# Four-bit feed-forward stage, first batch: the gate's last group read out of its bank by ScalarE and added by GpSimd

## The edit

In the first batch's eleven steps VectorE no longer adds bank 3 of the gate. ScalarE scales it into a new tile `gate_last`, after `even` and ahead of `high`, and GpSimd adds that tile in a second addition. The other three batches are left as they are.

```diff
+        gate_last = m.sbuf("gate_last", [P, 2, S])
...
+        def odds(n, g):
+            return n + 1 if n < NI else NI + 2 * (n - NI) + g // 2 + 1
...
@@ gpsimd
-                pool.wait_ge(gate_odd, 2 * n + 2)
-                pool.tensor_tensor(gate[:, n % 2, 0], gate[:, n % 2, 0], gate[:, n % 2, 1], ALU.add).then_inc(gate_summed, 1)
+                pool.wait_ge(gate_odd, odds(n, 3))
+                pool.wait_ge(gate_even, 2 * n + 2)
+                if n < NI:
+                    pool.tensor_tensor(gate[:, n % 2, 0], gate[:, n % 2, 0], gate[:, n % 2, 1], ALU.add).then_inc(gate_part, 1)
+                    pool.wait_ge(gate_part, n + 1)
+                    pool.wait_ge(gate_last_ready, n + 1)
+                    pool.tensor_tensor(gate[:, n % 2, 0], gate[:, n % 2, 0], gate_last[:, n % 2], ALU.add).then_inc(gate_summed, 1)
+                else:
+                    pool.tensor_tensor(gate[:, n % 2, 0], gate[:, n % 2, 0], gate[:, n % 2, 1], ALU.add).then_inc(gate_summed, 1)
...
@@ scalar
+            def last_part(n):
+                if n >= 2:
+                    act.wait_ge(h_ready, n - 1)
+                act.wait_ge(gate_ready, NG * n + NG)
+                act.activation(gate_last[:, n % 2], banks[4 + NG - 1][:], ACT.Copy, scale=scale(n, NG - 1, 0)).then_inc(gate_last_ready, 1)
...
                 even(n, 0)
                 even(n, 2)
+                if n < NI:
+                    last_part(n)
                 if n:
                     high(n - 1)
...
@@ vector
                 odd(n, 1)
-                odd(n, 3)
+                if n >= NI:
+                    odd(n, 3)
...
@@ tensor
                     if half:
-                        pe.wait_ge(*((gate_odd, 2 * n + g // 2 + 1) if g % 2 else (gate_even, 2 * n + g // 2 + 1)))
+                        if n < NI and g == NG - 1:
+                            pe.wait_ge(gate_last_ready, n + 1)
+                        else:
+                            pe.wait_ge(*((gate_odd, odds(n, g)) if g % 2 else (gate_even, 2 * n + g // 2 + 1)))
```

More of the change, by code:

```diff
@@ L2900, in fp4_ffn @@
             m.sem(n) for n in ("gate_ready", "gate_even", "gate_odd", "gate_summed", "silu_ready"))
+        gate_last_ready, gate_part = m.sem("gate_last_ready"), m.sem("gate_part")
         up_ready, up_first, up_rest = (m.sem(n) for n in ("up_ready", "up_first", "up_rest"))
```

## The program it belongs to

```python
w_gu = _dequant_fp4(gate_up_packed, gate_up_scales, 128)   # one scale per output and group of 128 inputs
w_down = _dequant_fp4(down_packed, down_scales, 128)
gate_up = jnp.einsum('bsh,oh->bso', x, w_gu)
gate, up = (gate_up[..., :I], gate_up[..., I:])            # I = 1408
h = jax.nn.silu(gate) * up
y = jnp.einsum('bsi,hi->bsh', h, w_down)
rms = jnp.sqrt(jnp.mean(y * y, axis=-1, keepdims=True) + EPS)
x = _layernorm(x + y / rms)
```

## The kernel as it stood

| what | value |
|---|---|
| time, median of 3 runs | 1638.34 us (1638.16 to 1638.59) |
| profiled execution: its own time, its span | 1640.29 us, 1638.4 us |
| first batch, 1345 to 1355 us: busy of 10 us | PE 9.20, DVE 9.35, ACT 4.98, POOL 6.60 |
| first batch, 1355 to 1365 us: busy of 10 us | PE 9.60, DVE 9.48, ACT 6.28, POOL 7.92 |
| third batch, 1480 to 1550 us: busy of 70 us | PE 69.30, DVE 47.54, ACT 38.23, POOL 39.74 |
| granted TensorE clock in all of these | 1.00 |

### One profiled run, no edit

The page is one execution under the profiler, slowest core; times in us unless marked ns, Lnnn a source line. Parts: engine busy times, 40 slices in busy tenths (PEclk is TensorE's granted clock), DMA queues, the critical chain, the costliest instruction groups (busy, mean ns, idle before and its releaser), DMA issues. The chain is left out here.

```text
span 1638.4 us, 25233 instructions
## 1 busy us (share of the span) xinstructions
PE 1540.7 (94%) x8092; PEld 1096.1 (67%) x8092; DVE 1277.9 (78%) x2303; ACT 956.1 (58%) x1997; POOL 762.0 (47%) x730
## 2 busy tenths in 40 slices
PE   8999999999977999999888999999899999999996
PEld 5788886666634566666666767676467767777774
DVE  6467666778989999997678687887779999767573
ACT  3212325888877676677566665766535555555544
POOL 5043356878732544552533233232144266656564
PEclk9999999999999999999998999999999999999998
DMA  7200017643120000003322122222143100000000
GB/s 231 78 1 26 1 52 199 194 146 113 54 78 1 1 1 1 1 1 83 113 78 75 43 78 60 58 78 74 57 130 90 46 1 1 8 20 26 1 26 26
DMA packets 67142, 96.20 MB, mean 59 GB/s; under 512 B 11972, under 2 KB 28868, under 8 KB 67012
## 3 DMA queue, kind: packets, MB, share of 16 engines
q1 hardware_dynamic: 60340, 81.73, 16.3%
q0 software_dynamic: 6144, 12.60, 3.0%
q10 hardware_dynamic: 528, 0.26, 0.1%
HBM read 56.80 MB, written 4.19 MB: 37 GB/s over the span
## 5 line engine op out<-in xcount | busy, mean ns | idle before, releaser
L1952 ACT ACTIVATE causal_probs<-bank,causal_neg 128x512 f32<-128x512 f32 (+3 forms) x256 | 134.6, 531 | 129.1 <-DVE causal_neg L2047 104.4
L3227 PE MATMUL bank<-fp_xT,fp_weights_values 128*128 128x512 f32 x704 | 187.8, 403 | 7.7 <-DVE fp_gate L3121 5.1
L3227 PEld LDWEIGHTS bank<-fp_xT,fp_weights_values 128*128 128x128 f32 x704 | 128.2, 188 | 55.3 <-DVE fp_gate L3121 12.3
L1219 POOL DMA_DIRECT2D causal_qS<-causal_qk x96 | 48.7, 514 | 186.8 <-DVE causal_qk L1211 153.7
L3254 PE MATMUL bank<-fp_wd,fp_hT 128*128 128x512 f32 x528 | 133.8, 394 | 1.4 <-POOL fp_hT L2944 1.1
L3130 DVE SCALAR_TENSOR_TENSOR fp_up<-bank,fp_weights_scales,fp_up 128x512 f32<-128x512 f32 x132 | 99.1, 751 | 45.0 <-ACT fp_up L3013 37.5
L3254 PEld LDWEIGHTS bank<-fp_wd,fp_hT 128*128 128x128 f32 x528 | 98.5, 188 | 25.8 <-issue 3.4
L1650 PE MATMUL bank<-weights_raw,ternary_qT 128*128 128x512 bf16 x448 | 106.9, 386 | 5.4 <-DVE ternary_z L1491 5.4
L1278 POOL TENSOR_TENSOR ternary_z<-ternary_z 128x1024 f32<-128x1024 f32 x16 | 38.8, 2424 | 152.1 <-DVE ternary_z L1491 142.9
L357 POOL TENSOR_TENSOR rope_qk<-rope_rot 128x512 f32<-128x512 f32 x32 | 42.9, 1342 | 142.6 <-DVE rope_rot L460 141.0
L906 DVE TENSOR_REDUCE heads_neg<-bank 128x1 f32<-128x512 f32 x128 | 86.0, 675 | 29.6 <-PE bank L965 29.5
(11 more groups left out here) (294 smaller groups left out, 4273.1 us busy)
## 6 DMA issues: line engine op xcount, KB each, us to landing
pairs_xd<-X SPq DMA_DIRECT2D x64, 128.0 KB, 2.6
pairs_cd<-in_ctx SPq DMA_DIRECT2D x64, 128.0 KB, 2.7
causal_qS<-causal_qk SPq DMA_DIRECT2D x96, 64.0 KB, 2.7
causal_qS<-causal_qk POOLq DMA_DIRECT2D x96, 64.0 KB, 2.5
causal_kS<-causal_qk SPq DMA_DIRECT2D x96, 64.0 KB, 2.6
causal_kS<-causal_qk POOLq DMA_DIRECT2D x96, 64.0 KB, 2.5
X<-in_x SPq DMA_DIRECT2D x4, 1024.0 KB, 7.8
heads_cT<-in_ctxT SPq DMA_DIRECT2D x4, 1024.0 KB, 5.6
```

Source lines behind the costliest of these rows:

```text
L1952: act.activation(probs_of(i)[:, h + one], view[:, one], ACT.Exp, bias=neg[:, G % 2, at:at + 1], accum_out=total[:, G % 2, at:at + 1]).then ...
L3227: last = pe.matmul(banks[4 + g][:], values[:, g, n % NI, of], xT[:, part, g], start=part == 0, stop=part == 1)
```

## Expected

In the first batch a GpSimd-ScalarE loop, almost as long as VectorE's work, was taken as the bound: 8 us more less 2 us gave 1638.3 + 6 = 1644.3 us, range 1639.5 to 1649; afterwards TensorE limits and nothing returns.

## Timing with the edit

The edit cost 0.56% of the run time.

The changed kernel takes 1646.83 us (median of 5 runs, 1645.24 to 1649.02) against 1638.34 us before: ratio 1.0056, 95% interval 1.0043 to 1.0069. It is slower by about 8.5 us.

A forecast was written before the change was run, and what follows sets the result against it.

The forecast's parts named there:

- VectorE is nearly full, but GpSimd's loop is almost as long, so the gain is capped and the addition is paid.: First batch: the GpSimd-ScalarE loop waits for VectorE only 0.56 us, the most regained; a second GpSimd addition adds 1.30 us.
- Were VectorE alone the limit, each step would shorten by the 0.70 us of the addition.: First batch: removing one of VectorE's two gate additions saves about 0.70 of 1.40 us per 7.18 us step, if VectorE alone limits.
- The rival forecast of 1632 us: First batch: double buffers absorb GpSimd's lag and VectorE paces; ten steps less 0.65 us each; faster by over 0.2%: chance 0.12.
- A step in which ScalarE does not sort the next batch's input costs about 0.7 us more.: First batch, three or four steps: high waits for GpSimd's product rather than the copies, so each costs about 0.7 us more.
- A step with a sort costs 1.4 us more.: First batch, four steps: 7.18 - 0.56 + 1.35 + 0.65 = 8.6 us each, 1.4 us more.
- The extra ScalarE copy: First batch, steps with a sort: one more ScalarE copy lengthens the loop by about 0.65 us, half of 1.26.
- The wait given back: First batch, GpSimd-ScalarE loop: its wait for VectorE, at most 0.56 us a step, is regained by the change.
- Steps 0 to 3 and slack between GpSimd and TensorE take 2 us off.: First batch's start: fewer weight splits, VectorE's shorter work may give 0.5 us a step; with slack used once, 2 us off.
- Steps 4 to 11 were put at +8 us: First batch: four steps with a sort and three or four without one together cost 8 us more.

## Looking back

### Why the prediction was right, and where a term was off

A step of the first batch makes one gate and up and unpacks one slice of the down weights. Before the change, GpSimd did four operations in such a step, 5.10 us, then waited 2.08 us for ScalarE's high part of the next slice, ahead of its split, which writes that slice's low part. The change gave it a fifth, of 1.29 us and about 0.1 us more for the wait on the first sum. That is the main cause of the 8.5 us: with this addition alone left out, and all else of the change kept, the kernel took 1638.3 us, 0.9998 of the time before.

- *VectorE is nearly full, but GpSimd's loop is almost as long, so the gain is capped and the addition is paid.* Right. A step grew from 7.17 to 8.25 us, and GpSimd's part of it from 5.10 to 6.50 us. With VectorE's cuts of the down weights left out of both kernels the change still cost 8.5 us by the medians, though VectorE then stood idle for 3.4 us of a step of 8.11 us; so it does not depend on how full VectorE is.
- *Were VectorE alone the limit, each step would shorten by the 0.70 us of the addition.* Not borne out. With the addition gone from VectorE and nothing added on GpSimd, the step stayed at 7.19 us. The deleted addition had run in the time in which TensorE refills a bank for up; VectorE's wait for that bank went from 0.24 to 0.89 us. GpSimd's round, 5.10 us and a gap of 2.08 us, was unchanged as well, and which of the two withheld the gain is open. The rival forecast of 1632 us built on this term and fell with it.
- *A step in which ScalarE does not sort the next batch's input costs about 0.7 us more.* Too small: 1.08 us. ScalarE's wait for VectorE was taken to vanish (0.56 us in the row that the forecast used; 0.70 us in a step without a sort). In such a step 0.38 us of it stayed, because VectorE's last cut now ran beside GpSimd's product and took 1.40 us instead of 0.42 us. The gap gave 0.33 us back and the addition took 1.40 us.
- *A step with a sort costs 1.4 us more.* The total is near in the first two, 1.28 and 1.24 us, but its terms are not. The extra ScalarE copy was put at 0.65 us; with that copy alone left out the step fell from 8.46 to 8.28 us only, so it was worth 0.18 us. The wait given back was put at 0.56 us, and without the copy it gave 0.33 us. In the last two such steps the cost was 1.07 and 1.09 us; they took 7.52 us before, not 7.18, since the weight slice is cut in two pieces there.
- *Steps 0 to 3 and slack between GpSimd and TensorE take 2 us off.* This is the term that failed: up to GpSimd's split in step 4 the stage took 31.62 us against 30.78 us before, a loss of 0.84 us. The forecast gave these steps VectorE's time back and did not ask what GpSimd does in them. Here are rows of GpSimd at the start of the stage, before (L2975 is its gate addition, L2984 its product with up):

```profile
1312.77 1.29 POOL L2975 TENSOR_TENSOR fp_gate<-fp_gate 128x512 f32<-128x512 f32 x1 [6.96 <-DVE fp_gate L3121]
...
1315.27 1.29 POOL L2984 TENSOR_TENSOR fp_up<-fp_up,fp_gate 128x512 f32<-128x512 f32 x1
...
1320.24 1.29 POOL L2984 TENSOR_TENSOR fp_up<-fp_up,fp_gate 128x512 f32<-128x512 f32 x1 [0.82 <-DVE fp_up L3130]
```

and in the changed kernel (L2983 and L2986 are the two gate additions, L2965 the split, L2997 the product):

```profile
1310.61 1.30 POOL L2983 TENSOR_TENSOR fp_gate<-fp_gate 128x512 f32<-128x512 f32 x1 [6.37 <-DVE fp_gate L3142]
1311.98 1.29 POOL L2986 TENSOR_TENSOR fp_gate<-fp_gate,fp_gate_last 128x512 f32<-128x512 f32 x1
1313.23 1.28 POOL L2965 TENSOR_TENSOR fp_wd<-fp_w,fp_wd 128x512 fp32r<-128x512 f32 x1
1314.47 1.28 POOL L2997 TENSOR_TENSOR fp_up<-fp_up,fp_gate 128x512 f32<-128x512 f32 x1
1315.71 1.29 POOL L2983 TENSOR_TENSOR fp_gate<-fp_gate 128x512 f32<-128x512 f32 x1
1317.08 1.28 POOL L2986 TENSOR_TENSOR fp_gate<-fp_gate,fp_gate_last 128x512 f32<-128x512 f32 x1
...
1319.56 1.29 POOL L2997 TENSOR_TENSOR fp_up<-fp_up,fp_gate 128x512 f32<-128x512 f32 x1
```

Counted from the stage's first gate matmul (1308.38 us before, 1306.81 us after), GpSimd's first addition starts 0.59 us earlier, since VectorE has one gate addition less to do. But the second addition stands ahead of the first product, which starts 0.77 us later (7.66 us against 6.89 us). From 1310.61 to 1326.01 us GpSimd ran twelve operations one behind the other, and from product to product the next two steps took 5.10 us each where they took 4.97 us before. GpSimd was the limit here at once. Even with the second addition left out, the stage reached the split in step 4 only 0.30 us earlier than before, so most of the 2 us was not there to be had.

The forecast sum was +6 us and the measured difference +8.5 us: 1644.3 us forecast, 1646.83 us measured. Steps 4 to 11 were put at +8 us and gave 6.84 + 1.08 = 7.92 us, and that this agrees so well is partly luck: four steps with a sort were put at 5.6 us and gave 4.68 us, three or four without one at about 2.4 us, and three gave 3.24 us. The early steps were put at -2 us together with the slack; they gave +0.84 us, and 0.49 us came back after the batch.

Could the place of the split in GpSimd's order have been the fault? With the split moved behind the additions the kernel took 1646.41 us, no better: GpSimd then waited 1.75 us for VectorE's gate addition. With the cuts alone left out it took 1644.51 us. Only with both did a step fall to 6.85 us and the kernel to 1637.74 us. Two loops pass through GpSimd's product: one through ScalarE's high parts, one through VectorE's stretched last cut, its scaling and its gate addition, and either holds the step at 8.1 to 8.3 us without the other.

### What to carry to other kernels

Before moving an operation off a busy engine, look at what runs beside it: if the next operation of that engine waits for something that the moved one had covered, here a bank refilled in 0.9 us, its time can turn into waiting. Then add the operation to the loop of the engine that takes it, counted from one waiting point to the same point a step later: an engine that is busy 6 to 8 of 10 us may have all its idle time inside a loop. When one edit against a suspected loop changes nothing, try it together with an edit against the second longest before dropping the suspicion.

### What the runs showed of the hardware

In these traces each of VectorE's short cuts that meets a running GpSimd operation waits out what is left of it. They took 0.29, 0.29 and 0.42 us at the start of the stage, with GpSimd idle, 0.88, 1.27 and 0.42 us in a step of the kernel before, and 0.99, 1.26 and 1.40 us in the changed kernel's step: 1.00 us became 2.57 and then 3.65 us. VectorE's gate addition, which reads a bank and one tile, took 0.74 us with GpSimd idle (1309.63 us) and 0.75 us beside GpSimd's product (1314.55 us). It goes the other way too. Without the cuts, VectorE's scaling of the weight, which reads two tiles, began 0.14 us after a GpSimd addition and took 1.70 us instead of 0.69 us, ending 0.55 us after it; the next GpSimd operation, begun in the meantime, took 1.72 us instead of 1.30 us.

The Trainium skill, page "SBUF — State Buffer", section "Who interferes with whom", states that the two engines have one pair of ports in common, held for a whole instruction by the one that comes first, and that VectorE contends for it in its two-port modes (a tensor_scalar between tiles may use one) and, against a GpSimd instruction that reads SBUF, with two inputs in SBUF, but not with a single input there outside those modes. By that rule the three cuts and the scaling can be held up and the additions from a bank cannot; the traces agree, with the numbers above.

The part of the kernel ahead of this stage is the same in all eight kernels, and yet the stage began anywhere from 1303.35 to 1308.64 us in their profiles. A difference of 1 or 2 us between medians should therefore be read beside the stage's own length. That length comes from one profile of each kernel, and how far it varies from run to run was not measured.
